# A four-layer program on one core: one variance for two norms, pieces of the second mixture elsewhere among the last recurrent steps, another VectorE order in attention

**Profile.** One profiled execution on the slowest core, in us unless ns is written; L12 is line 12 of the kernel. 1 busy time (PEld: TensorE's weight loads), 2 busy tenths in 40 slices (PEclk: granted clock), 3 DMA queues, 4 the chain that ended last, 5 costly groups with the idle time before them and its releaser, 6 DMA issues.

```text
span 1172.0 us, 22510 instructions
## 1 busy us (share of the span) xinstructions
PE 1084.2 (93%) x7970; PEld 921.8 (79%) x7970; DVE 774.1 (66%) x2291; ACT 655.8 (56%) x1294; POOL 440.9 (38%) x484
## 2 busy tenths in 40 slices
PE   4899999996599999999999999999998799999996
PEld 3777777775599999998778878887886689999995
DVE  3677777772345555465788888888888765656544
ACT  3577777773234343555667667766774235454542
POOL 4455555552340332050563563464354242202001
PEclk9799999999699999999999999999999789999998
DMA  3200000001210000000000002000000011000000
GB/s 86 72 2 0 0 0 0 0 1 36 63 46 1 1 2 28 1 29 1 1 1 28 1 2 63 1 2 1 4 26 1 1 55 28 2 10 1 10 1 19
DMA packets 23626, 18.36 MB, mean 16 GB/s; under 512 B 3400, under 2 KB 22384, under 8 KB 23536
## 3 DMA queue, kind: packets, MB, share of 16 engines
q1 hardware_dynamic: 23536, 17.19, 5.0%
HBM read 16.13 MB, written 1.05 MB: 15 GB/s over the span
## 4 chain that ended last, share of the span: by engine, by line
PE 57%; DVE 8%; ACT 6%; issue 3%; POOL 1%; POOLq 0%; DVEq 0%; ACTq 0%
PE ps L570 19%; PE ps L560 5%; PE ps L562 5%; PE ps L561 5%; PE ps L1254 3%; PE ps L728 3%; PE ps L1256 2%; PE ps L1255 2%; DVE m_M L1461 2%; PE ps L1230 2%; PE ps L1303 2%; PE ps L1207 1%; ACT m_xn L1388 1%; ACT L1406 1%; ACT L1378 1%
## 5 line engine op out<-in xcount | busy, mean ns | idle before, releaser
L674 DVE SCALAR_TENSOR_TENSOR tokens_a<-ps,gates,tokens_a 128x128 f32<-128x128 f32 x512 | 144.2, 344 | 202.1 <-PE ps L570 199.4
L296 POOL TENSOR_TENSOR probs<-probs,rden 128x1024 f32<-128x1024 f32 x64 | 121.3, 1895 | 119.6 <-DVE rden L271 119.6
L454 POOL TENSOR_TENSOR norm<-norm,neg_half 128x4 f32<-128x4 f32 x36 | 36.6, 1018 | 318.7 <-DVE norm L450 318.7
L600 ACT ACTIVATE tokens_b<-ps,cols 128x512 f32<-128x512 f32 x128 | 81.1, 684 | 117.5 <-PE ps L562 117.5
L600 ACT ACTIVATE f_hidden<-ps,cols 128x512 f32<-128x512 f32 x128 | 81.0, 684 | 101.3 <-PE ps L562 101.3
L570 PEld LDWEIGHTS ps<-W,f_hidden 128*128 128x128 f32 x1024 | 124.2, 192 | 5.2
L570 PEld LDWEIGHTS ps<-W,tokens_b 128*128 128x128 f32 x1024 | 124.1, 192 | 5.1
L570 PE MATMUL ps<-W,tokens_b 128*128 128x128 f32 x1024 | 124.6, 275 | 0.0
L570 PE MATMUL ps<-W,f_hidden 128*128 128x128 f32 x1024 | 124.4, 275 | 0.0
L226 ACT ACTIVATE probs<-ps,nm 128x256 f32<-128x256 f32 x256 | 118.4, 482 | 10.5 <-DVE nm L265 10.5
L560 PE MATMUL ps<-high,W1h 128*128 128x512 f32 x256 | 113.1, 442 | 0.0
(11 more groups left out here) (238 smaller groups left out, 2519.9 us busy)
## 6 DMA issues: line engine op xcount, KB each, us to landing
W<-in_L_ffn_w_dram SPq DMA_DIRECT2D x64, 128.0 KB, 2.3
m_cw<-in_L_attn_conv_w_dram SPq DMA_DIRECT2D x4, 768.0 KB, 4.0
in_all<-in_L_attn_in_w_dram SPq DMA_DIRECT2D x1, 1288.0 KB, 6.9
x_all<-in_L_attn_X_dram SPq DMA_DIRECT2D x4, 256.0 KB, 3.9
out_dram<-x_all SPq DMA_DIRECT2D x4, 256.0 KB, 2.3
probs<-in_L_attn_Wq_dram SPq DMA_DIRECT2D x1, 512.0 KB, 5.2
Wpost<-in_L_attn_Wpost_dram SPq DMA_DIRECT2D x4, 128.0 KB, 5.3
out_all<-in_L_attn_out_w_dram SPq DMA_DIRECT2D x1, 512.0 KB, 8.1
```

What stands on the lines that cost most here:

```text
L296: g.tensor_tensor(slot, slot, rden[:, j1 % 4, :].rearrange("p (w o) -> p w o", o=1).broadcast_to([P, W, 256]), ALU.mult).then_inc(s["n_rea ...
L600: last = a.activation(self.hidden[:, k % 2, h, :], self.H[:, (k + self.flip) % 2, h, :], self.func, bias=self.bias_of(n, h))
L674: last = v.scalar_tensor_tensor(out=acc[:, t, :], in0=self.Y[:, j % 2, t * P:(t + 1) * P], scalar=self.gates(of)[:, t, gate:gate + 1], in1 ...
```

**Starting point.**

| what | value |
|---|---|
| time, median of 3 | 1174.38 us (1172.32 to 1174.65) |
| the profiled execution's own time | 1173.71 us, its span 1172.0 us |
| TensorE matmul busy | 1084.2 us, 93% of the span |
| VectorE busy | 774.1 us, 66% |
| ScalarE / GpSimd busy | 655.8 us, 56% / 440.9 us, 38% |
| mean granted TensorE clock | 0.968 |
| 30 to 340 us (attention): TensorE busy, granted clock | 276.68 of 310.00 us, 0.93 |
| 880 to 920 us (end of the recurrence): TensorE, VectorE busy, clock | 33.66, 34.73 of 40.00 us, 0.91 |
| 920 to 960 us (opening of the second mixture): the same | 31.94, 25.59 of 40.00 us, 0.74 |
| 960 to 1130 us (second mixture): the same | 169.83, 98.27 of 170.00 us, 1.00 |
| 1130 to 1172 us (end): the same | 31.08, 18.61 of 42.00 us, 0.93 |

**Task.**

```python
# attention (8 sequences of 256, 16 heads in 4 groups, width 64)
raw  = einsum('bsgwe,btge->bstgw', Q, K * scale)
attn = softmax(raw, axis=2)
return X + einsum('bstgw,btge->bsgwe', attn, V).reshape(n, s, -1) @ Wpost
...
# last layer; the caller gives it x already normalised, so a norm is taken of a norm
n = layer_norm(x, g1, be1)
x = x + n + (n @ mix_w + mix_b)
res = x
n = layer_norm(x, g2, be2)
probs = softmax(n @ router_w); topw, topi = top_k(probs, 2)
h = silu(n @ w1[e] + b1[e]); y = h @ w2[e] + b2[e]
return res + sum over the two experts of topw * y
```

**Modification.** In attention VectorE subtracts the low part of Q in two halves, the first before the row maximum and the second behind it, and TensorE waits for each half just ahead of the two heads that read it. K is copied before the reciprocal instead of behind it. In the last layer the norm of the norm is worked out from one set of statistics: var(1+eps)+eps^2 gives the second scale, so a pass of statistics, a power on GpSimd and their waits are left out in each of the four quarters. The bias goes from PSUM into the accumulator by a VectorE addition that also adds the residual x_mid, instead of by a ScalarE copy; the addition of x_mid behind the last unit of a quarter is gone. The pieces of the first quarter are put at other places among the last recurrent steps, and gates and bias are now made behind unit 1 and unit 2 of the expert work on TensorE, where they stood behind unit 0. The last quarter is normalised, added (on VectorE, no longer on GpSimd) and stored in two halves.

```diff
@@ -148,7 +148,7 @@
             def project(n, g, b):
 
 
-                wait(pe, s["ql_sb"], n)
+                wait(pe, s["ql_sb"], 2 * n)
                 high, low = nTh[:, bass.ds(b * 256, 256)], nTl[:, bass.ds(b * 256, 256)]
                 for c in range(2):
                     cols = slice((g * 2 + c) * P, (g * 2 + c + 1) * P)
@@ -167,12 +167,12 @@
                     n, g, st = b * G + j // 2, j // 2, j % 2
                     ahead = next_group(j, b) if st == 0 else None
                     pe.wait_ge(s["q_sb"], n + 1)
-                    pe.wait_ge(s["ql_sb"], n + 1)
                     pe.wait_ge(s["k_sb"], 2 * n + 2)
                     wait(pe, s["p_ready"], k - 1)
                     for h in range(W):
                         o, c = 64 * (h % 2), h // 2
-
+                        if h % 2 == 0:
+                            pe.wait_ge(s["ql_sb"], 2 * n + c + 1)
                         scores = S[:, j % 2, 2 * (h % 2) + c, :]
                         qh, ql = (x[o:o + 64, g % 2, c, st * P:(st + 1) * P] for x in (Q, Ql))
                         kh, kl = (x[o:o + 64, g % 2, :] for x in (K, Kl))
@@ -245,9 +245,9 @@
                 wait(v, s["s_mm"], 2 * n - 2)
                 v.tensor_copy(Q[:, g % 2, :, :], Qp).then_inc(s["q_sb"], 1)
 
-            def low_q(n, g):
+            def low_q(n, g, c):
                 v.wait_ge(s["q_sb"], n + 1)
-                v.tensor_tensor(Ql[:, g % 2, :, :], Qp, Q[:, g % 2, :, :].bitcast(F32),
+                v.tensor_tensor(Ql[:, g % 2, c, :], Qp[:, c, :], Q[:, g % 2, c, :].bitcast(F32),
                                 ALU.subtract).then_inc(s["ql_sb"], 1)
 
             def emit(back, here):
@@ -260,24 +260,28 @@
                 if back(0):
                     k, j, b = back(0)
                     ahead = next_group(j - j % 2, b)
+                    if ahead and j % 2 == 1:
+                        low_q(ahead[0], ahead[1], 0)
                     v.wait_ge(s["s_mm"], k + 1)
                     wait(v, s["p_ready"], k - 1)
                     v.tensor_reduce(nm[:, j % 2, :], S[:, j % 2, :, :], AX.X, ALU.max,
                                     negate=True).then_inc(s["max_ready"], 1)
+                if ahead and j % 2 == 1:
+                    low_q(ahead[0], ahead[1], 1)
+                if ahead and j % 2 == 0:
+                    copy_k(ahead[0], ahead[1])
                 if back(1):
                     k1, j1, b1 = back(1)
                     v.wait_ge(s["p_ready"], k1 + 1)
                     wait(v, s["n_ready"], k1 - 3)
                     v.reciprocal(rden[:, j1 % 4, :], den[:, j1 % 4, :]).then_inc(s["r_ready"], 1)
                 if ahead and j % 2 == 0:
-                    copy_k(ahead[0], ahead[1])
                     high_q(ahead[0], ahead[1])
-                if ahead and j % 2 == 1:
-                    low_q(ahead[0], ahead[1])
 
             copy_k(0, 0)
             high_q(0, 0)
-            low_q(0, 0)
+            for c in range(2):
+                low_q(0, 0, c)
             steps(v, emit, 5)
...
+    def statistics_of_both(self, v, q, src):
+        for u in range(4):
+            v.bn_stats(self.stats[:, u, :], src[:, u, :]).then_inc(self.bn, 1)
+        v.wait_ge(self.bn, self.all_of(q))
+        for u in range(4):
+            v.bn_aggr(self.mv[:, u, :], self.stats[:, u, :]).then_inc(self.merged, 1)
+        v.wait_ge(self.merged, self.all_of(q))
+        v.tensor_scalar(self.tile[:, :, 9], self.mv[:, :, 1], 1.0 + EPS, EPS * EPS, ALU.mult, ALU.add)
+        v.tensor_scalar(self.tile[:, :, 8], self.mv[:, :, 1], EPS, None, ALU.add).then_inc(self.var_ready, 1)
+
+    def power_of_both(self, g, q):
+        g.wait_ge(self.var_ready, q + self.turn + 1)
+        g.tensor_tensor(self.tile[:, :, 10:12], self.tile[:, :, 8:10],
+                        self.mem.neg_half[:, 0:8].rearrange("p (t o) -> p t o", o=2), ALU.pow).then_inc(self.rstd_ready, 1)
+
+    def normalise_both(self, v, q, once, twice, src, again):
+        v.wait_ge(self.rstd_ready, q + self.turn + 1)
+        for u in range(4):
+            v.tensor_scalar(twice[:, u, :], src[:, u, :], self.mv[:, u, 0:1], self.tile[:, u, 11:12],
+                            ALU.subtract, ALU.mult).then_inc(again, 1)
+        for u in range(4):
+            v.tensor_scalar(once[:, u, :], src[:, u, :], self.mv[:, u, 0:1], self.tile[:, u, 10:11],
                             ALU.subtract, ALU.mult).then_inc(self.done, 1)
...
@@ -686,8 +714,8 @@
         for q in range(Q):
             for s in range(U):
                 step(eng, q, s)
-                if opened is not None and q == 0 and s == 0:
-                    opened()
+                if opened is not None and q == 0:
+                    opened(s)
...
-        for q in range(4):
+        for q in range(3):
             sp.wait_ge(x_final, q + 1)
             sp.dma_start(ex.quarter(out, q), ex.quarter(x_all, q)).then_inc(out_done, 16)
-        sp.wait_ge(out_done, 64)
+        for half in range(2):
+            two = slice(12 + 2 * half, 14 + 2 * half)
+            sp.wait_ge(x_final, 4 + half)
+            sp.dma_start(out[:, two, :], x_all[:, two, :]).then_inc(out_done, 16)
+        sp.wait_ge(out_done, 80)
...
-            if s == 15:
-                ex.act_bias(a, q)
...
             if s == 2:
                 v.wait_ge(x_added, q + 1)
-                plain.statistics(v, q, x)
+                plain.statistics_of_both(v, q, x)
             if s == 3:
-                plain.normalise(v, q, x_mid, x)
-                v.wait_ge(plain.done, plain.all_of(q))
-            if s == 4:
-                mixed.statistics(v, q, x_mid)
-            if s == 5:
-                mixed.normalise(v, q, mem.stage_a[:, q % 2, :, :], x_mid)
+                plain.normalise_both(v, q, x_mid, mem.stage_a[:, q % 2, :, :], x, mixed.done)
...
+            if s == 15:
+                v.wait_ge(ex.b_mm, q + ex.turn + 1)
+                v.tensor_tensor(tok.rearrange("p t d -> p (t d)"), ps[:, 6, :], x_mid.rearrange("p t d -> p (t d)"),
+                                ALU.add).then_inc(ex.acc_ready, 1)
 
         def behind(q, s):
             tok, x = ex.quarter(xm, q), ex.quarter(x_all, q)
             if s == 6:
                 v.wait_ge(ex.acc_done, 16 * q + 16 + ex.units)
-                v.tensor_tensor(tok, tok, ex.quarter(x2, q), ALU.add).then_inc(more_sb, 1)
-                v.wait_ge(more_sb, q + 1)
                 after.statistics(v, q, tok)
-            if s == 10:
+            if s == 10 and q < 3:
                 after.normalise(v, q, tok, tok)
+            if s == 10 and q == 3:
+                v.wait_ge(after.rstd_ready, 4)
+                for half in range(2):
+                    two = slice(2 * half, 2 * half + 2)
+                    for u in (2 * half, 2 * half + 1):
+                        v.tensor_scalar(tok[:, u, :], tok[:, u, :], after.mv[:, u, 0:1], after.rstd[:, u:u + 1],
+                                        ALU.subtract, ALU.mult).then_inc(after.done, 1)
+                    v.wait_ge(after.done, 12 + 2 * half + 2)
+                    v.tensor_tensor(x[:, two, :], x[:, two, :], tok[:, two, :], ALU.add).then_inc(x_final, 1)
...
-                plain.power(g, q)
-            if s == 4:
-                mixed.power(g, q)
+                plain.power_of_both(g, q)
             if s == 5:
-                g.wait_ge(mixed.done, mixed.all_of(q))
+                g.wait_ge(plain.done, plain.all_of(q))
                 g.tensor_tensor(ex.quarter(x2, q), ex.quarter(x2, q),
                                 w["mix_b"][:].rearrange("p (o d) -> p o d", o=1).broadcast_to([P, 4, P]),
...
+            if s == 10 and q < 3:
                 add(after, q, x_final)
...
+            beside(M, p, 0)
             if p == 1 and exists(U):
                 spread(U)
             carried_values(g, M, p)
+            beside(M, p, 1)
...
-            beside(M, p)
+            beside(M, p, 2)
...
-            def opened():
-                second.ahead(0, 14)
-                middle.output(31)
-                second.ahead(0, 15)
+            def opened(s):
+                if s == 0:
+                    middle.output(31)
+                if s == 1:
+                    second.ahead(0, 14)
+                if s == 2:
+                    second.ahead(0, 15)
...
-            def opened():
-                second.ahead(0, 14)
-                second.ahead(0, 15)
+            def opened(s):
+                if s == 1:
+                    second.ahead(0, 14)
...
-                for s in {(13, 1, 1): [0], (14, 0, 0): [1], (14, 0, 1): [2], (14, 1, 0): [3, 4], (14, 1, 1): [5],
-                          (15, 0, 1): [7, 8], (15, 1, 0): [9], (15, 1, 1): [11], (15, 1, 2): [12, 13]}.get((M, p, place), []):
+                for s in {(13, 1, 1): [0], (13, 1, 2): [1], (14, 0, 0): [2], (14, 0, 1): [3], (15, 0, 1): [7, 8],
+                          (15, 0, 2): [9], (15, 1, 1): [11], (15, 1, 2): [12, 13]}.get((M, p, place), []):
```

(29 more changed lines are left out.)

**After the run.** Run time went down by 1.1%.

The changed kernel takes 1160.39 us (median of 4, 1157.33 to 1161.17) against 1173.36 us for the kernel before; the ratio is 0.989, 95% interval 0.9876 to 0.9905. The profiled execution has a span of 1158.3 us, 13.7 us less than before.

The account below looks back on a forecast made before the run. TensorE was taken to bound attention and the second mixture, VectorE's norms between them, and norm, addition and store the end. Attention 4 us, opening 8 to 9 and end 1.2 sum to about 13.5 us: 1161 us, range 1153 to 1169.

Parts of the forecast that it names:

- Copying K ahead of the reciprocal saves 3 us: Attention: copying K before the 0.17 us reciprocal takes back perhaps 0.1 us of a 0.21 us wait, 32 times, 3 us.
- The halves of Q save 3 us and cost 2 us for an extra wait: Attention: Q's low half, split, saves some 0.1 us more per pair of steps, 3 us, against about 2 us extra wait.
- the rival by which the extra wait breaks the overlap of head pairs: Attention, 64 steps: 0.15 us lost each, and moved pieces delay the recurrence's scans as much as they help; 1179 us, slower 0.06.
- The second statistics were worth 2 us in the opening: Opening: one pass of statistics (0.88 us and its merge, add and power) leaves VectorE's chain, saving about 2 us.
- Normalising ahead of the last scan halves TensorE's wait for the second transposes: Opening: normalising behind unit 15's first pass should halve TensorE's 5.62 us idle before the second transposes, saving 2.5 us.
- The wait for the gates, 2.4 us, goes, and less work runs at the lower clock, 2 us: Opening: unit 1 fills TensorE's 2.44 us idle before the gates; less idle leaves less work at the lower clock, 2 us.
- The remaining expert units run as before: Second mixture, expert units after the opening: no change in time expected.
- The end, 1.2 us: End of the kernel: the 0.69 us addition goes, half of the 1.26 us addition overlaps with part of the normalisation; 1.2 us.

**Why the sum was right, and where its terms were not.**

The forecast was 13.5 us saved, 1161 us; the kernel saved 13.0 us by its medians and takes 1160.4 us. The causes of the gain, stated outright: attention became about 6 us shorter, because the scores no longer wait for the low part of Q (in every other step they start 1.01 instead of 1.18 us behind the product with V); the opening of the second mixture, from recurrence unit 13 to expert unit 5, became 7.8 us shorter, through the missing second statistics, the earlier normalisation and expert unit 1 ahead of the gates; the end became 1.6 us shorter; and 2.0 us were lost again at a new wait of TensorE in the first quarter. The mechanisms of the opening and the end were forecast in the main; in attention one of the two was wrong, and the loss was not foreseen. That the sum came so close is luck to that extent: its errors cancel.

- *Copying K ahead of the reciprocal saves 3 us*: wrong, 0. With Q's low part in two halves and K left behind the reciprocal the kernel took 1166.3 us, and a pair of attention steps 7.28 us, as with K moved too (7.45 us before the change). K's copy waits for the projection: it starts 0.43 us behind the last projection product in either order, and the 0.17 us reciprocal had fitted into that gap. The prediction saw that the projection ends only just before and still booked 0.1 us a pair.
- *The halves of Q save 3 us and cost 2 us for an extra wait*: under-sized. They save 0.17 us in each of 32 pairs, 5.4 us; alone they saved 6.6 us by the medians. What the first three pairs add can't be told: they last 15.8 to 18.8 us in profiled executions with the halves and 18.7 and 19.6 us without. The extra wait costs nothing that shows: the twelve score products take 0.90 us from their first start to the projection that follows, before (104.91 to 105.81 us) and after (102.09 to 102.99 us). No run shows the 2 us, nor the 0.15 us a step of the rival by which the extra wait breaks the overlap of head pairs.
- *The second statistics were worth 2 us in the opening*: right in size, 2.65 us, which the kernel with both sets of statistics lost there. The statistics themselves (1.4 us on VectorE, in place of a normalisation of 1.1 us) account for 0.45 us of it. 1.9 us come from the second normalisation, which then has to stand behind the scan and took 2.61 instead of 1.11 us, and 0.3 us from a stretch at the lower clock.
- *Normalising ahead of the last scan halves TensorE's wait for the second transposes (of the tokens for the router and the experts), 2.5 us*: the wait did fall from 5.62 to 2.53 us, but with the normalisation put back behind the scan only 1.6 us were lost. The prediction left out that the scan then comes about 1 us later (1.11 us is what the normalisation takes): right behind the transposes TensorE now waits 1.54 us for it, so its idle time fell from 5.62 to 4.07 us.
- *The wait for the gates, 2.4 us, goes, and less work runs at the lower clock, 2 us*: right together. With gates and bias back behind expert unit 0 the opening was 4.3 us longer, 3.25 us of it a wait, the rest work at a granted clock of 0.63. Before the change the series of eight bias products took 2.07 us at a granted clock of 0.50, in the changed kernel 1.15 us at 1.00. The two levels are 1.2 and 2.4 GHz, which the Trainium skill also states (TensorE: Matmul & The Clock Gate, Part 1: The HAM clock gate); the trace agrees with these two levels.
- *The remaining expert units run as before*: wrong, and the step that the prediction left out. They took 2.0 us more. The bias now comes behind expert unit 2's first products, and it is VectorE, no longer ScalarE, that takes it from PSUM. So VectorE starts to accumulate late: its addition waits 5.80 us, until 936.32 us, the statistics of the next quarter (1.4 us) that stood ahead of the bias before now come behind it, and TensorE waits 1.75 us for unit 0's accumulation. In the preparation of the next quarter the two normalisations now stand side by side and take 2.36 and 1.75 us; the accumulations behind them are late, and TensorE waits 1.80 us more. Either remedy removes that second wait: with the two normalisations two units apart the units behind unit 5 took 1.7 us less, and with gates and bias behind unit 0 they took 2.0 us less. Of the 4.3 us that the later gates save, 2.0 us are therefore given back. In one execution of the kernel with the old attention the granted clock fell to 0.50 behind this wait, and it cost 3.7 us. A third remedy, the addition of the bias behind those statistics, was not tried.
- *The end, 1.2 us*: 1.6 us measured. An addition of 0.69 us is gone; normalisation and addition, now in halves and with a last addition of 0.43 us in place of one of 1.26 us, take 2.04 instead of 2.45 us; and behind the last addition, where half as much is left to store, the span ends after 3.4 instead of 3.9 us.

The three parts of the opening, each taken back alone, cost 2.65, 1.6 and 4.3 us, 8.6 us in all against the 7.8 us that they gain together: they overlap a little.

**What to carry to other kernels.**

An operation that stands in front of a wait is not a cost if what is waited for comes later anyway: compare the start of the copy with the end of its producer before booking the move. Putting something that others wait for, such as gates and bias, later frees TensorE at once, but whoever consumes it (here VectorE's accumulation) starts with a backlog, and the next pieces of work that stand side by side in its order are then paid for. When a normalisation or another piece moves ahead of a scan, look for the wait that the later scan brings. Price parts of an opening by distances inside one trace, since the time ahead of it differs by microseconds between executions.

**What the runs showed of the hardware that was not expected.**

Four normalisations of 128x128 took 1.11 us in the opening, where GpSimd did nothing beside them, and 2.36 us and 1.75 us in the first quarter, where GpSimd was splitting weights (a cast of 0.40 us and a subtraction of 0.73 us, one behind the other); moved two units later, where GpSimd stood idle, they took 1.10 us again. A row of VectorE in the opening and two of GpSimd in the first quarter, both of the changed kernel:

```profile
888.83 1.11 DVE L484 TENSOR_SCALAR stage_a<-x_all,norm 128x128 f32<-128x128 f32 x4
...
946.37 0.73 POOL L545 TENSOR_TENSOR W1l<-W,W1h 128x256 fp32r<-128x256 f32 x1
...
947.52 0.73 POOL L545 TENSOR_TENSOR W1l<-W,W1h 128x256 fp32r<-128x256 f32 x1
```

Taken one by one, the eight normalisations in the first quarter are not all slower. They took 0.39, 0.89, 0.42, 0.90, 0.42, 0.90, 0.33 and 0.33 us, against 0.34 us each with GpSimd idle. The three long ones lasted from 946.29 to 947.18, 947.44 to 948.34 and 948.60 to 949.50 us; each encloses one of GpSimd's subtractions (946.37 to 947.10, 947.52 to 948.25, 948.67 to 949.41 us), and each ends 0.08 or 0.09 us behind it. The last two, behind the last subtraction, took 0.33 us. The subtractions kept their length (0.73 or 0.74 us, as at 952.92 us with no normalisation beside it), so beside them VectorE is held until the subtraction is over; the casts added 0.08 us at most.

The Trainium skill (SBUF — State Buffer, SBUF: two separate sides) says that GpSimd's operations and some of VectorE's, those in a mode that uses two ports and those with two inputs in SBUF, share one pair of ports as an exclusive lock: who starts first has it for its whole instruction, and the other is blocked. Being held for a whole subtraction fits that. Who is first does not come out of the recorded starts, as each long normalisation is recorded 0.07 or 0.08 us ahead of the subtraction; and no run here shows in which mode these normalisations ran, or took GpSimd's work away. By these rows GpSimd added 1.9 us to the two normalisations (4.11 against 2.21 us), as much as TensorE's new wait of 1.80 us; that the wait would be gone without it is an estimate.
